# A two-layer attention and feed-forward kernel on 8 cores: the convolution's left tap goes to GpSimd, the absolute maximum to one reduction over eight chunks

## The chip, the cores and the metric

The kernel runs on all 8 cores of one Trainium2 chip. Each core does its own half of one batch element (2048 of 4096 positions) and shares nothing with the others. The metric is the device time of the slowest core in microseconds.

## The reference, cut to what matters

```python
x = layernorm(x + attn(x))            # gated linear recurrence, products 1024x1024
x = layernorm(x + ffn(x))

def act_quant(x):                     # per position
    scale = 127 / clip(max(abs(x), axis=-1), 1e-5)
    return clip(round(x * scale), -128, 127) / scale

def ffn(x):
    h = einsum(act_quant(x), weight_quant(w1))       # 1024 -> 4096
    h = depthwise_conv1d(h, conv_w, conv_b)          # 3 taps along the positions
    h = silu(h)
    return einsum(act_quant(h), weight_quant(w2))    # 4096 -> 1024
```

The weights `w1` and `w2` are quantized to -1, 0, 1. `act_quant(h)` needs the largest absolute value over all 4096 channels of a position before any of them can be quantized.

## The kernel before, in words

Stage b does the attention layer, the first layer norm (a "ladder" of small operations for each of 17 tiles of 128 positions, `dve_tile`, `act_tile`, `pool_tile`) and the quantization of both weight matrices. Stage c does the feed-forward layer, which the change touches. The last three ladder tiles run inside the first 33 steps of stage c.

Stage c works on NG = 8 groups of GW = 256 positions, each in NP = 16 pieces of 256 channels. Step `i` is piece `p = i % 16` of group `L = i // 16`. Every engine runs its own hand-written loop over the steps; semaphores alone tie them together, and each engine takes its instructions in the written order. In step `i`, before the change:

- TensorE (`pe_stage_c`, L813): at p = 5 two small products that broadcast the quantization scales of group q = L - 1 into `ps_s` (L821); then `pe_m1` (L788), 16 products of 258 columns into one of two PSUM buffers `ps_m1`; then `pe_m2` for two half units of the second product (L769), 8 products of 512 columns into the two banks of `ps_o`, 26 steps behind the first product; at p = 10 the dequantization scales of the next group (L801); at p = 4 the transposes of the maxima (L843) into `ps_t`.
- VectorE (`dve_stage_c`, L1200): at p = 5 `dve_mx` (L1136 to L1142, scales from the transposed maxima); at p in QUANT_AT `dve_quant` (L1153, `hact` times `ps_s` to int16); `dve_evict` (L1126, PSUM to `hpre`); `dve_conv` of step i - 1 (left taps L1107, right taps L1115, each two instructions of 256 positions); `dve_max` of step i - 2 (L1170, running maximum in `rmax2`); an output half when one is ready (`dve_o_half`, L1187); a piece of the ladder (L991 to L1021).
- ScalarE (`act_stage_c`): `act_tap` (L1440, middle tap and bias into `sc_a`), `act_silu` of step i - 1 (L1451 SiLU into the ring `hact` of 48 chunks, L1455 Abs of it into `habs`), `act_cast` (L1462, int16 to bf16 `hq_b`), the output tiles' squares and normalization (L1469, L1474), ladder pieces.
- GpSimd (`pool_stage_b`, `pool_stage_c`): the ladder's columns and one addition of 1024 a tile (L1527 to L1572), the cast of the second weight pass (L1588, in stage b), and after all of these the columns of the output tiles (L1597 to L1612).
- SyncE: loads of weights and activations, residual loads and output stores.

The second PSUM buffer lets TensorE write piece n once piece n - 2 is evicted. An output tile of 128 positions takes 8 steps; TensorE may reuse a bank of `ps_o` when VectorE has taken its half (wait on `o_ev`). VectorE's eviction of piece n waits until the taps have read piece n - 2.

Of the kernel before, what the change touches and what calls it, by code (L numbers as in the profile page):

```python
# [14 lines left out]
OP = mybir.AluOpType  # L15
# [20 lines left out]
NU = 32  # L36
# [13 lines left out]
MXP = 4  # L50
# [4 lines left out]
NSTEP = M2_STEP + NP * NG + 3  # L55
# [96 lines left out]
def build_nc():  # L152
# [140 lines left out]
    habs = [at("tern", f"habs{i}", [128, 2 * GW]) for i in range(2)]  # L293
    rmax2 = at("tern", "rmax2", [128, 2 * GW])
    rmax = at("tern", "rmax", [128, GW])
# [510 lines left out]
    def pe_stage_c(pe):  # L806
# [6 lines left out]
        for i in range(M2_STEP + NP * NG + 1):  # L813
            L, p = divmod(i, NP)
            q, u = L - 1, i - M2_STEP
            if p == MXP + 1 and 0 <= q < NG:
# [8 lines left out]
            if L < NG:  # L825
                pe_m1(pe, L, p)
# [291 lines left out]
    def dve_evict(v, L, p):  # L1118
# [13 lines left out]
    def dve_mx(v, q):  # L1132
# [3 lines left out]
        v.tensor_reduce(ac[:, 0:2], ps_t[:, 0:GW].rearrange("p (c t) -> p c t", c=2),  # L1136
                        AX, OP.max).then_inc(mx_v, 1)
# [53 lines left out]
    def dve_stage_c(v):  # L1191
# [8 lines left out]
        for i in range(NSTEP):  # L1200
            L, p = divmod(i, NP)
            q = L - 1
            if p == MXP + 1 and 0 <= q < NG:
                dve_mx(v, q)
            if p in QUANT_AT and 0 <= q < NG:
                dve_quant(v, q, QUANT_AT[p])
            if i < NP * NG:
                dve_evict(v, L, p)
            if 1 <= i <= NP * NG:
                dve_conv(v, i - 1)  # L1210
            if 2 <= i <= NP * NG + 1:
                dve_max(v, *divmod(i - 2, NP))

# [535 lines left out]
```

## Time and profile before

| | us |
|---|---|
| median of 3 runs | 1220.99 (1220.83 to 1223.44) |
| span of the profiled execution, slowest core (core 7) | 1220.9 |
| spans of the 8 cores | 1210.8 to 1220.9 |
| first to last eviction of the first product (stage c's steps 0 to 127) | 662.7 to 1158.6 |

The profile is that of core 7. An engine's busy time counts instructions at work; a busy TensorE is not one at its peak, as matmuls are pipelined. In a timeline an instruction that is held up after its issue shows a longer duration, and the start-to-start distance of two instructions is a little shorter than the duration, since they overlap. A wait is put down to what came last.

### The profile page before, as it was taken

What the parts mean: (1) busy time and instruction counts of PE and PEld (TensorE: products, weight loads), DVE (VectorE), ACT (ScalarE), POOL (GpSimd) and SP (SyncE); (2) the same over time, 40 slices, a digit from 0 to 9 for tenths busy, and PEclk for the clock granted to TensorE, in tenths of its full rate; (3) what the DMA queues carried; (4) which work ended last, traced back from release to release, by engine and by line L of the source; (5) the groups of instructions that cost most, each with busy time, mean ns of one, the idle gap of its engine ahead of it and who ended that gap; (6) DMA issues with size and microseconds to landing.
All of it is one profiled execution on the core that took longest, in us unless ns stands there. A gap on an engine that the chain in (4) does not pass through costs nothing.

```text
span 1220.9 us, 26330 instructions; the slowest of 8 cores (1210.8 to 1220.9 us)
## 1 busy us (share of the span) xinstructions
PE 1103.6 (90%) x8622; PEld 846.2 (69%) x8622; DVE 811.3 (66%) x1502; ACT 792.7 (65%) x1248; POOL 229.5 (19%) x375
## 2 busy tenths in 40 slices
PE   5978999999999899899999665889999999999986
PEld 4457888988888788888887444556565656565633
DVE  4227554342526547466653998989898989898950
ACT  4147548586754747558463876978686878787842
POOL 0024012011212535354341111000000000000011
PEclk9899999999999999999999987999999999999999
DMA  8578768777653866776659210212021211210101
GB/s 249 174 224 271 227 186 249 211 242 244 211 182 89 238 186 203 245 227 230 170 193 259 83 53 28 53 36 61 36 61 36 60 37 43 55 35 36 35 35 69
DMA packets 85302, 169.74 MB, mean 139 GB/s; under 512 B 31796, under 2 KB 48855, under 8 KB 85168
## 3 DMA queue, kind: packets, MB, share of 16 engines
q1 hardware_dynamic: 77520, 146.60, 40.1%
q10 hardware_dynamic: 7648, 21.47, 5.1%
q8 instruction: 70, 1.15, 0.4%
q14 instruction: 64, 0.52, 0.1%
HBM read 138.41 MB, written 29.64 MB: 138 GB/s over the span
## 4 chain that ended last, share of the span: by engine, by line
PE 56%; DVE 15%; issue 13%; ACT 8%; DMA 3%; DVEq 1%; SPq 1%; POOL 1%; ACTq 1%; POOLq 0%
PE ps_a L714 10%; PE ps_a L715 10%; PE ps_a L716 10%; PE ps_o L769 8%; PE ps_m L788 7%; DVE hpre L1126 3%; DVE sc_a L1107 3%; DVE rmax L1170 2%; DVE sc_a L1115 2%; DMA stream<-w1t_f 2%; PE ps_a L684 2%; PE ps_a L686 2%; PE ps_a L685 2%; ACT sc_a L1440 1%; PE ps_tr L591 1%
## 5 line engine op out<-in xcount | busy, mean ns | idle before, releaser
L788 PE MATMUL ps_m<-r1qg,w1q 128*128 128x258 bf16 x2048 | 255.7, 280 | 27.9 <-DVE hpre L1126 27.9
L788 PEld LDWEIGHTS ps_m<-r1qg,w1q 128*128 128x128 fp8e4 x2048 | 202.5, 100 | 82.2 <-issue 34.3
L769 PE MATMUL ps_o<-w2q,hq_b 128*128 128x512 fp8e4 x1024 | 242.4, 381 | 13.7 <-DVE o_t L1187 10.6
L769 PEld LDWEIGHTS ps_o<-w2q,hq_b 128*128 128x128 bf16 x1024 | 98.5, 98 | 121.3 <-issue 27.7
L1440 ACT ACTIVATE sc_a<-hpre,s_convb,s_cw 128x256 f32<-128x256 f32 x256 | 139.0, 590 | 59.4 <-DVE hpre L1126 56.3
L714 PE MATMUL ps_a<-X_hi,Wout_hi 128*128 128x256 bf16 (+1 forms) x448 | 123.5, 276 | 12.4 <-DVE X_lo L1081 12.4
L715 PE MATMUL ps_a<-X_lo,Wout_hi 128*128 128x256 bf16 (+1 forms) x448 | 123.6, 276 | 0.0
L716 PE MATMUL ps_a<-X_hi,Wout_lo 128*128 128x256 bf16 (+1 forms) x448 | 123.2, 275 | 0.0
L715 PE MATMUL ps_a<-X_lo,Win_hi 128*128 128x256 bf16 (+1 forms) x448 | 122.0, 272 | 0.0
L715 PE MATMUL ps_a<-pB_l,WD_hi 128*128 128x256 bf16 (+1 forms) x448 | 122.0, 272 | 0.0
L714 PE MATMUL ps_a<-pB_h,WD_hi 128*128 128x256 bf16 (+1 forms) x448 | 122.0, 272 | 0.0
L714 PE MATMUL ps_a<-X_hi,Win_hi 128*128 128x256 bf16 (+1 forms) x448 | 121.9, 272 | 0.0
L716 PE MATMUL ps_a<-X_hi,Win_lo 128*128 128x256 bf16 (+1 forms) x448 | 121.7, 272 | 0.0
L716 PE MATMUL ps_a<-pB_h,WD_lo 128*128 128x256 bf16 (+1 forms) x448 | 121.6, 272 | 0.0
L1107 DVE SCALAR_TENSOR_TENSOR sc_a<-hpre,s_cw,sc_a 128x256 f32<-128x256 f32 x256 | 115.4, 490 | 0.8 <-ACT sc_a L1440 0.8
L1115 DVE SCALAR_TENSOR_TENSOR sc_a<-hpre,s_cw,sc_a 128x256 f32<-128x256 f32 x256 | 111.7, 476 | 0.3
L1088 DVE SCALAR_TENSOR_TENSOR zS<-ps_a,s_boutc,zS 128x256 f32<-128x256 f32 (+1 forms) x64 | 30.3, 483 | 114.9 <-PE ps_a L716 105.6
L1126 DVE SCALAR_TENSOR_TENSOR hpre<-ps_m,dqs 128x516 f32<-128x516 f32 x128 | 88.0, 688 | 23.6 <-PE ps_m L788 22.8
L1451 ACT ACTIVATE hact<-sc_a 128x512 f32<-128x512 f32 x128 | 79.9, 625 | 35.4 <-DVE sc_a L1115 34.4
L1455 ACT ACTIVATE habs<-hact 128x512 f32<-128x512 f32 x128 | 80.6, 630 | 19.5 <-ACT hact L1451 1.3
L1588 POOL CAST tb<-tk 128x1024 fp8e4<-128x1024 int16 x64 | 74.5, 1164 | 98.3 <-DVE tk L1031 68.7
L1153 DVE SCALAR_TENSOR_TENSOR hq_i<-hact,ps_s 128x1024 int16<-128x1024 f32 x64 | 77.4, 1213 | 10.5 <-PE ps_s L821 9.3
(173 smaller groups left out, 2071.2 us busy)
## 6 DMA issues: line engine op xcount, KB each, us to landing
stream<-w1t_f SPq DMA_DIRECT2D x64, 512.0 KB, 7.1
stream<-w2t_f SPq DMA_DIRECT2D x64, 512.0 KB, 5.4
stream<-xo_fm SPq DMA_DIRECT2D x16, 520.0 KB, 6.6
stream<-xq_fm SPq DMA_DIRECT2D x16, 520.0 KB, 4.8
xtm<-x_tm ACTq DMA_DIRECT2D x16, 512.0 KB
r_hbm<-ab ACTq DMA_DIRECT2D x16, 512.0 KB
o_t<-r_hbm SPq DMA_DIRECT2D x16, 512.0 KB, 3.3
out_tm<-o_t SPq DMA_DIRECT2D x16, 512.0 KB, 2.6
```

What stands on the lines that cost most here:

```text
L714: pe.matmul(od, W_hi[ph][:, wc:wc + 128], mh, start=(k == 0), stop=False)
L715: pe.matmul(od, W_hi[ph][:, wc:wc + 128], ml, start=False, stop=False)
L716: mm = pe.matmul(od, W_lo[ph][:, wc:wc + 128], mh, start=False, stop=(k == 7 and ph != 1))
L769: mm = pe.matmul(ps_o[:, nh * 512:(nh + 1) * 512], hq_b[g % 2][:, c * GW + si * 128:c * GW + si * 128 + 128], w2q[:, c * H + nh * 512:c * ...
L788: mm = pe.matmul(ps_m1[n % 2][:, i * 512:i * 512 + HW], w1q[:, c * DH + m * 128:c * DH + m * 128 + 128], r1qg[L % 2][:, c * RQW + 1:c * RQ ...
L1107: v.scalar_tensor_tensor(sa, h[:, 0:GW], s_cw[:, m:m + 1], sa, OP.mult, OP.add).then_inc(conv_c, 1)
L1115: v.scalar_tensor_tensor(sa, h[:, 2:2 + GW], s_cw[:, 64 + m:65 + m], sa, OP.mult, OP.add).then_inc(conv_d, 1)
L1126: v.scalar_tensor_tensor(hpre[n % 2][:].rearrange("p (c t) -> p c t", c=2), ps_m1[n % 2][:].rearrange("p (c t) -> p c t", c=2)[:, :, 0:HW] ...
L1153: v.scalar_tensor_tensor(hq_i[J % 2][:].rearrange("p (c t) -> p c t", c=4), hact[:, c0:c0 + 1024].rearrange("p (c t) -> p c t", c=4), 1.0, ...
L1440: a.activation(sc_a[n % 2][:, i * GW:(i + 1) * GW], hpre[n % 2][:, i * HW + 1:i * HW + 1 + GW], AF.Identity, bias=s_convb[:, m:m + 1], sca ...
L1451: a.activation(hact[:, c0:c0 + 2 * GW], sc_a[n % 2][:], AF.Silu).then_inc(conv_s, 1)
L1455: a.activation(habs[n % 2][:], hact[:, c0:c0 + 2 * GW], AF.Abs).then_inc(h_abs, 1)
```

## The change

GpSimd takes the left tap: two multiplies into a tile of its own (`t_left`) and one addition of 512 onto `sc_a` in every step (`pool_conv`), ahead of the output columns and the ladder's operations, which now stand in one loop of steps. VectorE keeps the right taps, at the end of its step, behind a wait for GpSimd's addition. The Abs pass on ScalarE and the running maximum are gone; after every fourth step VectorE reduces eight chunks of `hact` (2048 elements, read with a step of 256 elements, that is 1 KiB) with the absolute value applied, and after the fourth block combines the four blocks to two halves. TensorE transposes four blocks, not two, at p = 3, and the scale broadcast stands at p = 5 behind that step's first product. `dve_evict` now comes first in VectorE's step. The output tiles' normalization is one step later.

```diff
@@
-MXP = 4
+MXP = 3
@@ pe_stage_c
-            if p == MXP + 1 and 0 <= q < NG:
+            if L < NG:
+                pe_m1(pe, L, p)
+            if p == MXP + 2 and 0 <= q < NG:
                 pe.wait_ge(mx_v, 3 * q + 2)
...
-            if L < NG:
-                pe_m1(pe, L, p)
...
-                pe.wait_ge(h_max, (NP + 1) * (q + 1))
+                pe.wait_ge(h_max, 5 * (q + 1))
...
-                for si in range(2):
-                    tr = pe.transpose(ps_t[:, si * 128:(si + 1) * 128],
-                                      rmax[:, si * 128:(si + 1) * 128], s_idf[:])
+                for b in range(4):
+                    tr = pe.transpose(ps_t[:, b * 128:(b + 1) * 128],
+                                      rmax2[:, b * 128:(b + 1) * 128], s_idf[:])
@@ dve_conv
+        v.wait_ge(conv_c, n + 1)
         for i in range(2):
...
-            v.wait_ge(conv_a, k + 1)
-            v.scalar_tensor_tensor(sa, h[:, 0:GW], s_cw[:, m:m + 1], sa, OP.mult, OP.add
-                                   ).then_inc(conv_c, 1)
...
             v.scalar_tensor_tensor(sa, h[:, 2:2 + GW], s_cw[:, 64 + m:65 + m], sa, OP.mult,
                                    OP.add).then_inc(conv_d, 1)
@@ dve_evict
             v.wait_ge(conv_a, 2 * (n - 1))
+            v.wait_ge(conv_l, 2 * (n - 1))
             v.wait_ge(conv_d, 2 * (n - 1))
@@ dve_max
-            v.tensor_tensor(rmax2[:], rmax2[:], habs[n % 2][:], op=OP.max
-                            ).then_inc(h_max, 1)
...
+    def dve_max(v, L, b):
+        n = NP * L + 4 * b + 3
+        c0 = ((n - 3) % (RING // 2)) * 2 * GW
+        r = rmax4[:, b * GW:(b + 1) * GW]
+        v.wait_ge(conv_s, n + 1)
...
+        v.tensor_reduce(r, hact[:, c0:c0 + 8 * GW].rearrange("p (c t) -> p t c", c=8), AX,
+                        OP.max, apply_absolute_value=True).then_inc(h_max, 1)
+        if b == 3:
+            v.wait_ge(h_max, 5 * L + 4)
+            v.scalar_tensor_tensor(rmax2[:], rmax4[:, 0:2 * GW], 1e-5,
+                                   rmax4[:, 2 * GW:4 * GW], OP.max, OP.max
+                                   ).then_inc(h_max, 1)
@@ dve_stage_c
+            if i < NP * NG:
+                dve_evict(v, L, p)
             if p == MXP + 1 and 0 <= q < NG:
                 dve_mx(v, q)
+            if i - 2 in range(3, NP * NG, 4):
+                dve_max(v, *divmod((i - 2) // 4, 4))
             if p in QUANT_AT and 0 <= q < NG:
                 dve_quant(v, q, QUANT_AT[p])
-            if i < NP * NG:
-                dve_evict(v, L, p)
-            if 1 <= i <= NP * NG:
-                dve_conv(v, i - 1)
-            if 2 <= i <= NP * NG + 1:
-                dve_max(v, *divmod(i - 2, NP))
...
             if i < LADDER_STEPS:
                 dve_tile(v, NSLOT + i)
+            if 1 <= i <= NP * NG:
+                dve_conv(v, i - 1)
@@ act_silu
-        a.wait_ge(conv_s, n + 1)
-        if n >= 2:
-            a.wait_ge(h_max, (NP + 1) * ((n - 2) // NP) + (n - 2) % NP + 1)
-        a.activation(habs[n % 2][:], hact[:, c0:c0 + 2 * GW], AF.Abs).then_inc(h_abs, 1)
@@ act_stage_c
-            tn, r = divmod(i - M2_STEP - 10, 8)
+            tn, r = divmod(i - M2_STEP - 11, 8)
@@ GpSimd
+    def pool_conv(gp, n):
+        p = n % NP
+        t = t_left[0]
+        gp.wait_ge(h_ev, n + 1)
+        if n >= 1:
+            gp.wait_ge(conv_c, n)
+        for i in range(2):
+            m = 2 * p + i
+            gp.tensor_scalar(t[:, i * GW:(i + 1) * GW], hpre[n % 2][:, i * HW:i * HW + GW],
+                             s_cw[:, m:m + 1], None, OP.mult).then_inc(conv_l, 1)
+        gp.wait_ge(conv_l, 2 * n + 2)
+        gp.wait_ge(conv_a, 2 * n + 2)
+        gp.tensor_tensor(sc_a[n % 2][:], sc_a[n % 2][:], t[:], op=OP.add
+                         ).then_inc(conv_c, 1)
...
+        for i in range(NSTEP):
+            if i < NP * NG:
+                pool_conv(gp, i)
+            tn, r = divmod(i - M2_STEP - 9, 8)
+            if r == 0 and 0 <= tn < 2 * NG:
+                pool_o_mean(gp, tn)
+            tn, r = divmod(i - M2_STEP - 10, 8)
+            if r == 0 and 0 <= tn < 2 * NG:
+                pool_o_scale(gp, tn)
+            if i < LADDER_STEPS:
+                pool_tile(gp, NSLOT + i)
```

## Rows read from the trace of the kernel before

**Rows 1.** The page's part 1: busy time of each engine.
```profile
PE 1103.6 (90%) x8622; PEld 846.2 (69%) x8622; DVE 811.3 (66%) x1502; ACT 792.7 (65%) x1248; POOL 229.5 (19%) x375
```

**Rows 2.** Windows: start:end, length, busy time by engine, granted clock, DMA share, GB/s.
```profile
662.72:717.45 54.73, 36.63 (x301) 28.79 (x299) 52.58 (x104) 41.83 (x69) 7.43 (x15) 0.97 0.36 106
717.45:765.47 48.02, 29.11 (x200) 21.47 (x200) 42.10 (x79) 34.17 (x55) 7.09 (x14) 0.79 0.09 34
765.47:1158.57 393.10, 367.63 (x2473) 242.76 (x2474) 366.71 (x739) 307.45 (x503) 31.94 (x88) 0.99 0.15 44
```

**Rows 3.** Waits of TensorE: total us, times, longest.
```profile
PE ps_s L821 <- DVE acol L1142: 24.4, 8, 9.1
PE ps_o L769 <- DVE o_t L1187: 10.6, 22, 1.5
```

**Rows 4.** Windows, as rows 2, of two whole rounds of 16 steps.
```profile
1001.30:1063.39 62.09, 58.55 (x399) 38.87 (x398) 58.10 (x118) 48.07 (x80) 4.87 (x14) 1.00 0.15 42
1063.39:1125.05 61.66, 58.12 (x397) 38.68 (x396) 58.00 (x118) 48.24 (x80) 4.88 (x14) 1.00 0.11 41
```

**Rows 5.** Timeline around steps 63 and 64: start, us, engine, line, operation.
```profile
905.65 1.94 PE L788 MATMUL ps_m<-r1qg,w1q 128*128 128x258 bf16 x16
...
907.42 1.89 PE L769 MATMUL ps_o<-w2q,hq_b 128*128 128x512 fp8e4 x8
...
907.89 1.21 DVE L1153 SCALAR_TENSOR_TENSOR hq_i<-hact,ps_s 128x1024 int16<-128x1024 f32 x1
...
909.02 0.69 DVE L1126 SCALAR_TENSOR_TENSOR hpre<-ps_m,dqs 128x516 f32<-128x516 f32 x1
909.15 1.94 PE L788 MATMUL ps_m<-r1qg,w1q 128*128 128x258 bf16 x16
...
909.62 0.87 DVE L1107 SCALAR_TENSOR_TENSOR sc_a<-hpre,s_cw,sc_a 128x256 f32<-128x256 f32 x2
...
910.41 0.88 DVE L1115 SCALAR_TENSOR_TENSOR sc_a<-hpre,s_cw,sc_a 128x256 f32<-128x256 f32 x2
...
911.20 0.69 DVE L1170 TENSOR_TENSOR rmax<-rmax,habs 128x512 f32<-128x512 f32 x1
...
911.80 0.69 DVE L1126 SCALAR_TENSOR_TENSOR hpre<-ps_m,dqs 128x516 f32<-128x516 f32 x1
```

**Rows 6.** Lines by form, VectorE and TensorE: busy us, mean ns, idle before.
```profile
L1187 DVE SCALAR_TENSOR_TENSOR o_t<-ps_o,acol,o_t 128x512 f32<-128x512 f32 x32 | 23.6, 745 | 24.0 <-PE ps_o L769 24.0
...
L1016 DVE TENSOR_REDUCE lc<-ab 128x1 f32<-128x1024 f32 x16 | 19.4, 1213 | 0.9 <-ACT ab L1344 0.9
...
L1136 DVE TENSOR_REDUCE acol<-ps_t 128x2 f32<-128x256 f32 x8 | 3.3, 413 | 4.3 <-PE ps_t L843 4.3
...
L843 PE MATMUL ps_t<-s_idf,rmax 128*128 128x128 f32 x16 | 3.3, 291 | 0.0
```

**Rows 7.** Lines by form, GpSimd.
```profile
L1588 POOL CAST tb<-tk 128x1024 fp8e4<-128x1024 int16 x64 | 74.5, 1164 | 98.3 <-DVE tk L1031 68.7 <-DMA w1q_hbm<-tb 21.7 <-DMA w2q_hbm<-tb 7.8
...
L1527 POOL TENSOR_TENSOR xtm<-xtm,s_betb 128x1024 f32<-128x1024 f32 x16 | 37.7, 2358 | 45.5 <-DMA xtm<-x_tm 45.5
...
L1599 POOL TENSOR_SCALAR tcl<-tcl 128x1 f32<-128x1 f32 x16 | 3.5, 221 | 2.6 <-POOL tcl L1597 2.6
```

**Rows 8.** Timeline of GpSimd and VectorE, at three places where both work.
```profile
485.82 1.28 DVE L1009 SCALAR_TENSOR_TENSOR t_s<-t_s,lc,xtm 128x1024 f32<-128x1024 f32 x1
...
486.10 1.90 POOL L1588 CAST tb<-tk 128x1024 fp8e4<-128x1024 int16 x1 [1.43 <-DVE tk L1031]
...
499.20 1.04 POOL L1588 CAST tb<-tk 128x1024 fp8e4<-128x1024 int16 x1 [2.32 <-DMA w1q_hbm<-tb]
...
499.29 1.21 DVE L1016 TENSOR_REDUCE lc<-ab 128x1 f32<-128x1024 f32 x1
...
726.70 2.34 POOL L1527 TENSOR_TENSOR xtm<-xtm,s_betb 4x1024 f32<-4x1024 f32 x1
...
726.91 2.80 DVE L1107 SCALAR_TENSOR_TENSOR sc_a<-hpre,s_cw,sc_a 128x256 f32<-128x256 f32 x2
```

More of the change, by code:

```diff
@@ L54 @@
 M2_STEP = NP + M2P
-NSTEP = M2_STEP + NP * NG + 3
+NSTEP = M2_STEP + NP * NG + 4
 RQW = 384
@@ L292, in build_nc @@
     sc_a = [at("stream", f"sc_a{i}", [128, 2 * GW]) for i in range(2)]
-    habs = [at("tern", f"habs{i}", [128, 2 * GW]) for i in range(2)]
     rmax2 = at("tern", "rmax2", [128, 2 * GW])
-    rmax = at("tern", "rmax", [128, GW])
+    rmax4 = at("tern", "rmax4", [128, 4 * GW])
+    t_left = [at("tern", "t_left0", [128, 2 * GW])]
     hq_b = [at("mid", "hq_b0", [128, 32 * GW], BF16), at("z", "hq_b1", [128, 32 * GW], BF16)]
@@ L368, in build_nc @@
     conv_a = sem("conv_a")
+    conv_l = sem("conv_l")
     conv_c = sem("conv_c")
@@ L1573, in pool_tile, with pool_unit @@
                              op=OP.mult).then_inc(lad_g, 1)
+    def pool_unit(gp, slot):
+        u = tern_at(slot - 1)
+        if u and u[0] == "t2":
+            k = (u[1] - 1) * NU + u[2]
+            wait_used(gp, *u)
+            if k >= 4:
+                gp.wait_ge(tb_st[k % 4], 16 * (k // 4))
+            gp.tensor_copy(tb[k % 4][:], tk[k % 2][:], saturate=False
+                           ).then_inc(t2_cast, 1)
     def pool_stage_b(gp):
@@ L1579, in pool_stage_b @@
         gp.wait_ge(c_late, 16 * NLATE)
-        for slot in range(LOOP_SLOT, NSLOT + LADDER_STEPS):
+        for slot in range(LOOP_SLOT, NSLOT):
             pool_tile(gp, slot)
-            u = tern_at(slot - 1)
-            if u and u[0] == "t2":
-                k = (u[1] - 1) * NU + u[2]
-                wait_used(gp, *u)
-                if k >= 4:
-                    gp.wait_ge(tb_st[k % 4], 16 * (k // 4))
-                gp.tensor_copy(tb[k % 4][:], tk[k % 2][:], saturate=False
-                               ).then_inc(t2_cast, 1)
@@ new lines, in pool_stage_b @@
+            pool_unit(gp, slot)
+    def pool_conv(gp, n):
[12 more added lines that the diff above has]
+                         ).then_inc(conv_c, 1)
@@ new lines, in pool_o_mean @@
+    def pool_o_mean(gp, tn):
+        c, b = tcl[tn % 2], OC * tn
+        gp.wait_ge(o_ev, 2 * tn + 2)
+        if tn >= 2:
+            gp.wait_ge(o_nrm, tn - 1)
+        gp.tensor_tensor(c[:, 3:4], c[:, 0:1], c[:, 1:2], op=OP.add).then_inc(o_col, 1)
+        gp.wait_ge(o_col, b + 1)
+        gp.tensor_scalar(c[:, 4:5], c[:, 3:4], -1.0 / H, None, OP.mult
+                         ).then_inc(o_col, 1)
+        gp.wait_ge(o_col, b + 2)
+        gp.tensor_tensor(c[:, 5:6], c[:, 4:5], c[:, 4:5], op=OP.mult).then_inc(o_col, 1)
@@ new lines, in pool_o_scale @@
+    def pool_o_scale(gp, tn):
+        c, b = tcl[tn % 2], OC * tn
+        gp.wait_ge(o_sq, tn + 1)
+        gp.tensor_scalar(c[:, 6:7], c[:, 2:3], 1.0 / H, EPS, OP.mult, OP.add
+                         ).then_inc(o_col, 1)
+        gp.wait_ge(o_col, b + 4)
+        gp.tensor_tensor(c[:, 7:8], c[:, 6:7], c[:, 5:6], op=OP.subtract
+                         ).then_inc(o_col, 1)
+        gp.wait_ge(o_col, b + 5)
+        gp.tensor_tensor(c[:, 8:9], c[:, 7:8], s_mhalf[:], op=OP.pow).then_inc(o_col, 1)
+        gp.wait_ge(o_col, b + 6)
+        gp.tensor_tensor(c[:, 9:10], c[:, 4:5], c[:, 8:9], op=OP.mult
+                         ).then_inc(o_col, 1)
@@ new lines, in pool_stage_c @@
+    def pool_stage_c(gp):
+        gp.wait_ge(t2_cast, 2 * NU)
+        for i in range(4):
+            gp.wait_ge(tb_st[i], 16 * 2 * NU // 4)
+        gp.wait_ge(cw_v, 1)
+        for i in range(NSTEP):
[9 more added lines that the diff above has]
+                pool_tile(gp, NSLOT + i)
```

58 lines of the change are left out of this document (8 added, 50 removed).

## The prediction

> **What bounds the kernel now.** I read the busy shares first: TensorE is busy for 90% of the span, VectorE for 66% [rows 1]. An average over stages with different limits says little, so I cut the span by the first and last evictions of the first product, the part that the change touches [rows 2]. The attention before 662.7 us and the tail after 1158.6 us keep their instructions. Between them lie three stretches of step n = 0 to 127. In steps 0 to 15 (54.7 us) VectorE is busy 52.6 and TensorE 36.6: VectorE bounds. Steps 16 to 25 (48.0 us) hold VectorE at 42.1 and a mean granted clock of 0.79, between TensorE's levels of 1.2 and 2.4 GHz: inside it TensorE stands idle for 9.1 us before the first scale broadcast [rows 3]. Steps 26 to 127 take 393.1 us, or 3.89 a step, with both engines above 93%.
>
> Two whole rounds of 16 steps at full clock show the balance [rows 4]: 62.09 and 61.66 us, TensorE busy 58.5 and 58.1, VectorE 58.1 and 58.0. One step shows how [rows 5]. TensorE's product starts recur after 3.50 us where nothing stops it (905.65, 909.15; of it 1.75 for the first product, 1.75 for the second, which starts at 907.42), so 16 steps cost 56.0 and the small transposes and broadcasts the other 2. VectorE's shortest step is 2.79 us: eviction 0.60, two left taps 0.79, two right taps 0.79, running maximum 0.60, all start to start. A quantization adds 1.13 (907.89 to 909.02), every second step. Steps of 3.9 therefore follow VectorE, steps of 2.79 work off the backlog. What a round lacks to TensorE's 58.2 is waiting: TensorE waits 24.4 us in 8 times for the scale that VectorE makes from the maxima (9.1 in the first, (24.4 - 9.1) / 7 = 2.2 in each other), and 10.6 us for the output halves [rows 3].
>
> **VectorE after the change.** Off go 32 left taps a round at 0.395 (12.6 us) [rows 5], 16 maxima at 0.60 (9.6) and the folding of their halves (some 0.4). On come four reductions over 2048 elements, one combining instruction of 512 (0.6) and a longer reduction of the transposed maxima (0.3). The reduction does not occur before; the nearest rows reduce 1024 contiguous elements in 1.213 us and 256 in 0.413 [rows 6], a slope of 1.04 ns. So 2048 take an estimated 1.213 + 1024 x 1.04 = 2.28 us, about 2.2 start to start. The lower end is that; the upper, since here each element lies 1 KiB from the last, is the slowest rate an elementwise row shows, GpSimd's 2.36 us for 1024 [rows 7], or 4.7. I take 2.2, being the same operation. Sum: 58.1 - 22.6 + 8.8 + 0.9 = 45.2 us a round, 2.8 a step. VectorE leaves the critical path.
>
> The Trainium skill's SBUF — State Buffer (Specifications) gives 16-byte lines that want two hits each for full bandwidth, and its Vector Engine (DVE) Microarchitecture Reference (Measured stream behaviour on trn2) 1.73 ns a column with one source hopping at every element. By that the reduction would take an estimated 3.6 us and the time would be near 1201. No row here strides so; it is a rival below.
>
> **ScalarE** loses one Abs of 0.6 us a step and was busy 48 of 62 us [rows 4], so this is worth nothing directly: it stood at 3.0 us a step, under TensorE's 3.5, and a round would gain nothing from ScalarE unless that were passed.
>
> **GpSimd after the change** is what can spoil it. It had 4.9 us of work a round [rows 4]. Each step now issues two multiplies of 256 and an add of 512. A 128x1 operation takes 0.22 and the one-input cast of 1024 takes 1.04 at best (1.164 mean), a slope of 0.8 ns, so a multiply is 0.43. The two-input add of 1024 takes 2.36, a slope of 2.1 ns, so 512 take 1.28. With 0.15 us to see its own semaphore a step costs 2.3 (estimates from [rows 7]). Bounds on a multiply: 0.22, and 0.76 at the add's slope.
>
> Does it run beside VectorE? The trace says not always [rows 8]. GpSimd's add starts at 726.70 and runs 2.34; VectorE's two left taps, both operands in SBUF, start at 726.91 and take 2.80 in place of 0.87. The other way, a cast issued at 486.10 under a two-operand instruction takes 1.90 in place of 1.04. But a reduction at 499.29 beside a cast keeps 1.21 and 1.04. So right taps (two SBUF operands) exclude GpSimd; eviction, quantization (one operand in PSUM) and the new reduction should not. The blocked cast ended at 488.00, only 0.90 after the instruction before it (485.82 + 1.28 = 487.10). So the fixed part overlaps, and a right tap should hold GpSimd for its 256 elements alone, 0.27 by the slope above, or 0.54 a step.
>
> This is milder than the rule in the Trainium skill (SBUF — State Buffer, SBUF: two separate sides), by which the winner keeps the pair of ports for the whole instruction. By it the right taps would hold GpSimd for 0.87 a step [rows 5], and the first 16 steps about 5 us more than below, giving some 1192.
>
> GpSimd per step: 2.3 + 0.54 + 0.3 (the old column operations) = 3.1, below 3.5. VectorE's wait for the add is covered too: the add of step n is ready about 0.7 + 2.3 + 0.5 = 3.5 us after eviction n starts, and the right taps of n come after eviction n+1, at 3.5 + 0.6. That cover is thin, 0.6 us. If it goes, the right taps slip, then SiLU and the next evictions; TensorE tolerates this for about one step, as it has two PSUM buffers.
>
> **The scale broadcast** is moved: transposes at place 3 (four, not two), broadcast at place 5 behind that step's first product. Block 3 of the maxima is reduced at place 1, so the transposes find it ready. VectorE's scale work of some 1.2 us runs during place 4's second product and place 5's first (3.5 us). The wait of 2.2 us a round goes; two more transposes of 0.29 cost 0.6 [rows 6]. What is late next is the output half at place 9: eviction 0.6, reduction 2.2, quantization 1.13 and the half itself 0.75 [rows 6] end 4.7 us after the first product, and TensorE wants that PSUM bank at 1.75 + 0.88 + 1.75 = 4.4. Price 0.3, and with jitter 0.7. At place 1 no quantization stands before it and it ends at 3.55, in time.
>
> **Sum.** Rounds: from 393.1 / 101 x 16 = 62.3 to TensorE's busy 58.2 + 0.6 + 0.7 = 59.5, 2.8 us a round, 6.3 rounds: 18 us. Steps 16 to 25: VectorE's 42.1 loses 10 pairs of left taps (7.9) and 10 maxima (6.0), gains three reductions (6.6): 35; GpSimd needs 28 + 7.1 [rows 2] = 35; the 9 us stall goes. I take 36, saving 12. Steps 0 to 15: VectorE 52.6 - 12.6 - 8.4 + 6.6 = 38, but GpSimd 16 x 2.3 + 7.4 [rows 2] = 44, plus up to 8.6 of exclusion; with its order (its ladder operations wait for VectorE and ScalarE in line with the taps) I take 52, saving 3. Tail: half of the last round's 2.2 at the broadcast, 1, as nothing paces it there. The normalization moves one step later, and with it SyncE's store and the residual load queued behind it; the load is due some 12 steps on, about 40 us. The number of DMAs is the same. ScalarE's SiLU now waits for the block's reduction of 24 steps before, long done; the eviction waits also for GpSimd's multiplies of two steps before, done unless GpSimd is the bound. Together 34 us. Off the profiled execution's 1220.9, which stands 0.1 below the median of 1220.99: **1187 us**.
>
> **Rivals.** *Strided reduction* (chance 0.25). At the midpoint of its bounds, 3.5 us, the output half ends at 4.9 at place 1 and 6.0 at place 9, costing 2 more a round (13 us), and little more in steps 0 to 25, where GpSimd bounds equally: 1201. At 4.7 it is 1220. For it: no row shows such a read. Against: a reduction writes little and is one stream.
>
> *GpSimd close to the bound* (0.12). Exclusion by whole instructions gives 2.3 + 0.87 + 0.3 = 3.5 a step, multiplies of 0.76 give 2.95 + 0.54 + 0.3 = 3.8. The first leaves no slack, some 1200. The second makes rounds of 61 and steps 0 to 25 of 26 x 3.5 + 14.5 = 105: 8 gained, 2 lost, 1214. I write 1209.
>
> *Slower: GpSimd is the new bound* (0.08). Both at once: 2.95 + 0.87 + 0.3 = 4.1 a step. It decides from 3.89 a step, the pace of today. 101 x 4.1 = 414 and 26 x 3.8 + 14.5 = 113 against 393 and 103: 1252. For it: the row where VectorE lost 1.9 us to one GpSimd add [rows 8].
>
> *More than forecast* (0.10): exclusion rarely met, steps 0 to 15 down to 44 and no jitter: 1176.
>
> *The stall only moves* (0.05): the change does not do what its new order says, and the broadcast still waits 2.2 a round: 14 come back, 1201.
>
> **The numbers.** The forecast has 0.40, its own range 1180 to 1196. The rivals have 0.60. The range 1173 to 1213 takes in the strided case except its worst end, most of the near-bound case and most of the better one; left out are the slower case and slivers, under 0.2. Faster by over 0.2% (2.4 us, about what a measurement can tell): forecast, better case, most of the strided and near-bound cases, 0.89; within 0.2%: 0.03; slower 0.08.
>
> **What would show it.** Right: rounds of 58.5 to 60 us with TensorE above 97%, VectorE near 45 a round; the broadcast waiting for nothing; reductions at 2.3; GpSimd at 2.3 to 2.8 a step and right taps now and then stretched by up to 1.1. Wrong: reductions of 3.5 or more with output halves as TensorE's releaser (strided); VectorE's right taps waiting for GpSimd's add while TensorE waits for evictions (GpSimd bound); steps 0 to 15 no shorter than 54 would put GpSimd's price above mine.

## The result: slower, and the profile after

The changed kernel took 1297.72 us (median of 4 runs, 1295.9 to 1299.12) beside 1221.79 for the kernel before: 1.0617 times its time, 95% interval 1.0598 to 1.0636. The forecast was 1187, the range 1173 to 1213. I was wrong in sign, and every time in the range is too low.

The stage stretched everywhere. The first 26 steps (first eviction at 664.25 us, the 27th at 780.88) took 116.6 us for 102.8 before, the other 102 (to the last eviction at 1229.74) 448.9 for 393.1 [rows 2]. A round of 16 steps at TensorE's pace shows it best. Page part 1, then the windows view of a round (eviction to eviction; time in the window, then busy time by engine):

```profile
span 1297.6 us, 26055 instructions; the slowest of 8 cores (1286.2 to 1297.6 us)
PE 1135.1 (87%) x8638; PEld 863.7 (67%) x8638; DVE 796.1 (61%) x1150; ACT 714.7 (55%) x1120; POOL 645.6 (50%) x759
```
```profile
879.67:951.61 71.94, 62.01 (x400) 40.98 (x398) 55.63 (x74) 38.44 (x63) 56.91 (x63) 0.93 0.14 41
```

71.9 us a round for 62 [rows 4]. No engine is full, though VectorE, forecast at 45, has 55.6, and GpSimd, forecast at some 50 with its pauses, is busy for 56.9 without them. Waits of TensorE, to set against [rows 3]:

```profile
PE ps_o L769 <- DVE o_t L1176: 64.7, 15, 5.9
PE ps_m L788 <- DVE hpre L1118: 38.9, 19, 5.3
...
PE ps_s L823 <- DVE acol L1135: 4.6, 1, 4.6
```

The wait for the scales is nearly gone, as forecast (24.4 in 8 times before, 4.6 once). In its place TensorE waits 64.7 us for output halves. In the round above it waits for nothing else, twice, at place 1 and at place 9 (the round's timeline; start, length, and in brackets the wait before it):

```profile
885.76 1.40 PE L769 MATMUL ps_o<-w2q,hq_b 128*128 128x512 fp8e4 x4 [4.45 <-DVE o_t L1176]
...
921.94 1.87 PE L769 MATMUL ps_o<-w2q,hq_b 128*128 128x512 fp8e4 x4 [5.48 <-DVE o_t L1176]
```

Together 9.93 us, all that TensorE is idle (71.94 - 62.01). The rest of the round's growth is its own work, 62.0 us at a granted clock of 0.93 for 58.5 at 1.00. The groups view says which operations are longer than I had priced them (mean ns, then the idle time before them and its releasers):

```profile
L1588 POOL TENSOR_SCALAR t_left<-hpre,s_cw 128x256 f32<-128x256 f32 x256 | 262.3, 1035 | 81.2 <-DVE hpre L1118 71.0 <-POOL sc_a L1592 10.0
L1592 POOL TENSOR_TENSOR sc_a<-sc_a,t_left 128x512 f32<-128x512 f32 x128 | 166.7, 1302 | 31.7 <-POOL t_left L1588 24.4 <-ACT sc_a L1428 5.6 <-DVE hpre L1118 1.8
...
L1106 DVE SCALAR_TENSOR_TENSOR sc_a<-hpre,s_cw,sc_a 128x256 f32<-128x256 f32 x256 | 142.5, 597 | 44.1 <-POOL sc_a L1592 43.5
L1160 DVE TENSOR_REDUCE rmax<-hact 128x256 f32<-128x2048 f32 x32 | 117.6, 3674 | 3.5 <-ACT hact L1440 1.9 <-issue 0.2
```

The multiply takes 1.04 us in the mean for a forecast 0.43, the reduction 3.67 for 2.28. The timeline of plain steps and one with a reduction (start, length, engine, line) shows what each does:

```profile
1014.47 1.10 DVE L1106 SCALAR_TENSOR_TENSOR sc_a<-hpre,s_cw,sc_a 128x256 f32<-128x256 f32 x2 [0.38 <-POOL sc_a L1592]
...
1014.52 2.12 POOL L1588 TENSOR_SCALAR t_left<-hpre,s_cw 128x256 f32<-128x256 f32 x2 [0.17 <-POOL sc_a L1592]
...
1016.85 1.27 POOL L1592 TENSOR_TENSOR sc_a<-sc_a,t_left 128x512 f32<-128x512 f32 x1 [0.21 <-POOL t_left L1588]
...
1018.23 1.10 DVE L1106 SCALAR_TENSOR_TENSOR sc_a<-hpre,s_cw,sc_a 128x256 f32<-128x256 f32 x2 [0.73 <-POOL sc_a L1592]
...
1018.29 2.12 POOL L1588 TENSOR_SCALAR t_left<-hpre,s_cw 128x256 f32<-128x256 f32 x2 [0.17 <-POOL sc_a L1592]
...
1018.82 1.94 PE L788 MATMUL ps_m<-r1qg,w1q 128*128 128x258 bf16 x16
...
1021.98 1.10 DVE L1106 SCALAR_TENSOR_TENSOR sc_a<-hpre,s_cw,sc_a 128x256 f32<-128x256 f32 x2 [1.84 <-POOL sc_a L1592]
...
1023.20 0.70 DVE L1118 SCALAR_TENSOR_TENSOR hpre<-ps_m,dqs 128x516 f32<-128x516 f32 x1
...
1024.02 3.65 DVE L1160 TENSOR_REDUCE rmax<-hact 128x256 f32<-128x2048 f32 x1
...
1027.79 0.69 DVE L1164 SCALAR_TENSOR_TENSOR rmax<-rmax 128x512 f32<-128x512 f32 x1
...
1028.39 0.74 DVE L1176 SCALAR_TENSOR_TENSOR o_t<-ps_o,acol,o_t 128x512 f32<-128x512 f32 x1
...
1029.29 1.56 PE L769 MATMUL ps_o<-w2q,hq_b 128*128 128x512 fp8e4 x4 [4.17 <-DVE o_t L1176]
```

In these plain steps GpSimd never waits for another engine. Its period is 1018.29 - 1014.52 = 3.77 us: 2.12 for the pair of multiplies, 0.21, 1.27 for the sum, 0.17. Already above TensorE's 3.5. In the reduction's step VectorE is away for 3.65 us, the combining instruction and the output half stand behind it, and TensorE waits 4.17 us for that half's PSUM bank. The block also starts late: that step's first product, begun at 1018.82, ended at 1020.76, but VectorE came to its eviction only at 1023.20, behind right taps that had waited 1.84 us for GpSimd's sum. Two causes in one queue, then, and each had to be tried alone.

### The profile page after: what moved, and what is told of

It is laid out like the page before. It is cut to its first block, busy times and chain, and to the rows that moved or that the text cites. A ratio compares the mean times of both kernels' runs of the same rounds, so it can differ in the third digit from the quotient of the medians.

```text
span 1297.6 us, 26055 instructions; the slowest of 8 cores (1286.2 to 1297.6 us)
## 1 busy us (share of the span) xinstructions
PE 1135.1 (87%) x8638; PEld 863.7 (67%) x8638; DVE 796.1 (61%) x1150; ACT 714.7 (55%) x1120; POOL 645.6 (50%) x759
## 4 chain that ended last, share of the span: by engine, by line
PE 56%; POOL 14%; issue 10%; DVE 10%; ACT 7%; DMA 2%; ACTq 1%; DVEq 0%; POOLq 0%; SPq 0%
PE ps_a L714 10%; PE ps_a L715 10%; PE ps_a L716 10%; PE ps_o L769 8%; POOL t_left L1588 7%; PE ps_m L788 7%; POOL sc_a L1592 4%; DVE sc_a L1106 3%; DVE rmax L1160 2%; PE ps_a L684 2%; PE ps_a L685 2%; PE ps_a L686 2%; DVE hq_i L1146 2%; ACT sc_a L1428 1%; PE ps_tr L591 1%
## 5 line engine op out<-in xcount | busy, mean ns | idle before, releaser
L769 PE MATMUL ps_o<-w2q,hq_b 128*128 128x512 fp8e4 x1024 | 252.8, 392 | 67.8 <-DVE o_t L1176 64.7
L788 PE MATMUL ps_m<-r1qg,w1q 128*128 128x258 bf16 x2048 | 275.5, 293 | 38.9 <-DVE hpre L1118 38.9
L1588 POOL TENSOR_SCALAR t_left<-hpre,s_cw 128x256 f32<-128x256 f32 x256 | 262.3, 1035 | 81.2 <-DVE hpre L1118 71.0
L788 PEld LDWEIGHTS ps_m<-r1qg,w1q 128*128 128x128 fp8e4 x2048 | 213.4, 105 | 104.3 <-issue 47.5
L1440 ACT ACTIVATE hact<-sc_a 128x512 f32<-128x512 f32 x128 | 80.3, 627 | 211.9 <-DVE sc_a L1106 211.8
L1592 POOL TENSOR_TENSOR sc_a<-sc_a,t_left 128x512 f32<-128x512 f32 x128 | 166.7, 1302 | 31.7 <-POOL t_left L1588 24.4
L1106 DVE SCALAR_TENSOR_TENSOR sc_a<-hpre,s_cw,sc_a 128x256 f32<-128x256 f32 x256 | 142.5, 597 | 44.1 <-POOL sc_a L1592 43.5
L1160 DVE TENSOR_REDUCE rmax<-hact 128x256 f32<-128x2048 f32 x32 | 117.6, 3674 | 3.5 <-ACT hact L1440 1.9
```

Of the source, the lines that this page charges most:

```text
L769: mm = pe.matmul(ps_o[:, nh * 512:(nh + 1) * 512], hq_b[g % 2][:, c * GW + si * 128:c * GW + si * 128 + 128], w2q[:, c * H + nh * 512:c * ...
L788: mm = pe.matmul(ps_m1[n % 2][:, i * 512:i * 512 + HW], w1q[:, c * DH + m * 128:c * DH + m * 128 + 128], r1qg[L % 2][:, c * RQW + 1:c * RQ ...
L1106: v.scalar_tensor_tensor(sa, h[:, 2:2 + GW], s_cw[:, 64 + m:65 + m], sa, OP.mult, OP.add).then_inc(conv_d, 1)
L1160: v.tensor_reduce(r, hact[:, c0:c0 + 8 * GW].rearrange("p (c t) -> p t c", c=8), AX, OP.max, apply_absolute_value=True).then_inc(h_max, 1)
L1588: gp.tensor_scalar(t[:, i * GW:(i + 1) * GW], hpre[n % 2][:, i * HW:i * HW + GW], s_cw[:, m:m + 1], None, OP.mult).then_inc(conv_l, 1)
L1592: gp.tensor_tensor(sc_a[n % 2][:], sc_a[n % 2][:], t[:], op=OP.add).then_inc(conv_c, 1)
```

## Experiments

The experiments ran on four chips, on which the kernel before took a median of 1221.7 (e1 to e4), 1219.0 (e5 to e8), 1221.8 (e9 to e11) and 1225.8 us (e12). A difference between kernels of two of these groups carries up to 7 us of that; each ratio is to the kernel before on the same chip. Medians of the kernels:

| maximum | left tap on VectorE | left tap on GpSimd |
|---|---|---|
| Abs and running maximum, last in the step | 1200.6 (e5) | 1280.9 (e7) |
| block reduction, read contiguously | 1232.0 (e6) | 1264.6 (e1) |
| block reduction, read with a 1 KiB step | 1287.5 (e4) | 1297.7 (the change) |

### e1_contig and e6_dve_contig: the reduction without its stride

```diff
-        v.tensor_reduce(r, hact[...].rearrange("p (c t) -> p t c", c=8), AX,
+        v.tensor_reduce(r, hact[...].rearrange("p (t c) -> p t c", c=8), AX,
```

The maxima are then taken over the wrong elements, in the same number. e6 also has the left taps back on VectorE.

> The changed kernel with its reduction reading contiguous elements (the eight that are maximized together are neighbours, so the maxima are over wrong elements and the output differs; the count of 2048 elements and all else stay). Theory R (the strided reduction of 3.67 us, 32 of them, holds evictions and output halves back, and this is the loss): the reduction falls to 2.3 us, a round of 16 steps from 71.9 to about 66, the time from 1297.7 to about 1255. Theory G (GpSimd's 3.77 us a step is the loss, the reductions only fill its time): the rounds stay above 70, the time above 1285. If both bind, GpSimd's own 65.3 us a round is the floor under R's number.

> The changed kernel with the left tap back on VectorE and the reduction reading contiguous elements (maxima over wrong elements). VectorE has 58.2 us of work a round, as much as before. If the size of the reduction's block is what holds the rest back (theory R), shortening it by 1.4 us gains as much here as with GpSimd at work, 33 us: 1287 to about 1254. If work sums alone decide, rounds come to about 60 and the time to 1205 to 1215.

e1 took 1264.58 (ratio 1.0346, 1.0323 to 1.037), e6 1231.96 (1.0103, 1.0077 to 1.0129). The view by tile of e1 and of the change (ns min/median/max):

```profile
L1160 DVE TENSOR_REDUCE rmax<-hact x32: 2274/2285/2287, 684.4 to 1205.5; 128x256 f32<-128x2048 f32 x32
```
```profile
L1160 DVE TENSOR_REDUCE rmax<-hact x32: 3592/3674/3742, 684.7 to 1237.9; 128x256 f32<-128x2048 f32 x32
```

Contiguous, it takes 2.285 us: my price of 2.28, made from [rows 6], was that of a contiguous read. The stride alone adds 1.39 us, 61%. It is worth 33 us with the left tap on GpSimd and 55.5 us with it on VectorE, for 32 x 1.39 = 44 us of VectorE's time. Both missed their numbers: e1 came 10 us above what the reduction alone was to give, with rounds of 66 to 68 us, near the 65.3 of GpSimd's own steps; e6 fell between its two. The table also says that even the contiguous block costs 31 us against the running maximum where VectorE has the left taps (e6 against e5; the two differ in the place of the maximum as well).

### e4_left_dve: the left tap back on VectorE

```diff
-            if i < NP * NG:
-                pool_conv(gp, i)
```

`dve_conv` is that of the kernel before again, both taps; the reduction keeps its stride.

> The changed kernel with the left tap back on VectorE, the strided reduction kept. VectorE then has 9.7 + 25.3 + 15.4 + 9.0 + 3.0 + 1.4 = 63.8 us a round. Theory R alone: the blocks of 3.67 now stand in an even fuller queue, the time stays at 1290 or above. Theory G alone: the time falls to 1221 or below. Both: rounds of 65 to 68, 1240 to 1265.

1287.48 us (ratio 1.054, 1.0509 to 1.0571). Windows of a round of e4 and of e6:

```profile
942.06:1012.72 70.66, 61.89 (x400) 40.70 (x399) 64.59 (x105) 38.34 (x63) 3.79 (x14) 0.93 0.14 41
```
```profile
919.84:983.16 63.32, 59.21 (x397) 39.49 (x396) 59.12 (x105) 38.22 (x63) 3.91 (x14) 0.97 0.16 45
```

This is near what the reductions alone were to give (1290 or more), far from 1240 to 1265 for both causes. With GpSimd down to 3.8 us a round, e4's VectorE is busy for 64.6 us of 70.7: four reductions of 3.67 with the combining cost more than the sixteen maxima they replace, 58.1 - 10 + 14.7 + 0.9 = 63.7 against 58.1. Without the stride it is 59.1, about the old sum, and the round is still 63.3. There the lump itself costs: TensorE waits 27.5 us for output halves, against 2.1 in e5 (e6 first).

```profile
PE ps_o L769 <- DVE o_t L1184: 27.5, 21, 2.6
```
```profile
PE ps_o L771 <- DVE o_t L1189: 2.1, 4, 0.8
```

### e2_imm: a constant in place of the weight column

```diff
-                             s_cw[:, m:m + 1], None, OP.mult).then_inc(conv_l, 1)
+                             0.25, None, OP.mult).then_inc(conv_l, 1)
```

This leaves the left tap's weights out.

> The changed kernel with GpSimd's two multiplies by a constant in place of the per-channel column (the left tap's weights are left out). It measures what the multiply of 256 f32 costs without the pointer scalar: 0.43 us if the column is what makes it 0.93, 0.93 if GpSimd's f32 multiply itself is that slow. Theory G: if it falls to 0.43, a GpSimd step falls from 3.77 to 2.8 and the time below 1265. Theory R: the time stays within 10 us of 1297.7, since the reductions still block. If the multiply stays at 0.93, neither is tested and the time stays.

1277.66 us (ratio 1.0463, 1.0444 to 1.0483). Left tile by tile, e2 first:

```profile
L1588 POOL TENSOR_SCALAR t_left<-hpre x256: 839/849/2677, 661.2 to 1212.3; 128x256 f32<-128x256 f32 x128
```
```profile
L1588 POOL TENSOR_SCALAR t_left<-hpre,s_cw x256: 912/926/2746, 665.1 to 1233.6; 128x256 f32<-128x256 f32 x128
```

The column explains 0.08 us of the multiply's 0.93; the rest is the operation itself. The time was to stay if the multiply did, and it did not: 128 pairs, each 2 x 0.077 us shorter in the median, are 19.7 us, and the kernel became 20.1 us shorter. The near equality proves little, since in the mean, holdups counted, a multiply went from 1.035 to 0.913 us, 31 us in all. What it shows is that GpSimd's chain is on the path that sets the time; e1 shows the same of the reductions.

### e3_runmax, e8_red_last and e7_pool_oldmax: where the maximum stands

e3 has the change's GpSimd part and the Abs and running maximum of before, placed where the change puts the reduction. e7 is e3 with the maximum last in the step; e8 is the change with the reduction moved there:

```diff
-            if i - 2 in range(3, NP * NG, 4):
-                dve_max(v, *divmod((i - 2) // 4, 4))
...
             if 1 <= i <= NP * NG:
                 dve_conv(v, i - 1)
+            if i - 2 in range(3, NP * NG, 4):
+                dve_max(v, *divmod((i - 2) // 4, 4))
```

> The changed kernel with the maximum as before (Abs on ScalarE, running maximum of 512 elements each step, two transposes), left tap still on GpSimd. Theory R alone: GpSimd would not bind, and the time falls below the kernel before, to 1190 to 1200. Theory G alone: it stays near 1290. Both: the rounds fall to GpSimd's 16 x 3.77 + 5 = 65.3, the time to about 1250, still slower than before.

> All of the change's work, with the strided reduction last in VectorE's step, behind quantization, output half and right taps. If its cost is what it delays inside its step (the output halves that TensorE waits 64.7 us for), that wait goes and the time falls by 30 us or more, to 1245 to 1265, where GpSimd's 65.3 us a round is the floor. If any place is as bad, since the next eviction waits behind the block all the same, the time stays at 1290 to 1305.

> Left tap on GpSimd, maximum as before but last in VectorE's step, so that it does not wait for a fresh Abs. Theory G: GpSimd's 3.77 us in each plain step and its 2.5 us of columns for each output tile make rounds of 65 and 1235 to 1250. Theory R alone: 1190 to 1205. The difference to the run with the new order alone is the price of the left tap on GpSimd.

e3 took 1309.99 (ratio 1.0725, 1.0691 to 1.0758), above all that was expected, and tells little: VectorE waited 113.5 us for Abs passes that it now asked for too early in the step, an error of my placing. e8 took 1292.38 (1.059, 1.0558 to 1.0623), with 53.7 us of waits for output halves still: placed last, the block delays the next eviction and half instead. Placing does not cure it (the second case expected). e7, free of both faults, took 1280.87 (1.0501, 1.0472 to 1.0531): the left tap alone, 80 us over e5, where GpSimd's own steps were to give 1235 to 1250. Its timeline:

```profile
1008.62 1.26 POOL L1600 TENSOR_TENSOR sc_a<-sc_a,t_left 128x512 f32<-128x512 f32 x1 [0.21 <-POOL t_left L1596]
...
1010.06 2.48 POOL L1596 TENSOR_SCALAR t_left<-hpre,s_cw 128x256 f32<-128x256 f32 x2 [0.17 <-POOL sc_a L1600]
...
1010.35 0.88 DVE L1108 SCALAR_TENSOR_TENSOR sc_a<-hpre,s_cw,sc_a 128x256 f32<-128x256 f32 x2 [2.19 <-POOL sc_a L1600]
```

GpSimd follows itself here with no wait for another engine; its pair of multiplies, 1.83 us where nothing disturbs it (at 1006.58), takes 2.28 to 2.48 beside taps and maxima. VectorE's taps wait 133.4 us in 102 times for the sum. A round is 68.5 us, 4.3 a step.

### e5_order and e11_tile_last: the order alone

e5 has both taps and the old maximum on VectorE, and of the change only its order: eviction first in VectorE's step, transposes at place 3, broadcast at place 5 behind the first product, the later normalization, the ladder's pieces ahead of the taps and GpSimd's one loop.

```diff
-            if p == MXP + 1 and 0 <= q < NG:
+            if L < NG:
+                pe_m1(pe, L, p)
+            if p == MXP + 2 and 0 <= q < NG:
...
+            if i < NP * NG:
+                dve_evict(v, L, p)
```

> Only the new order: left tap on VectorE and Abs with the running maximum as in the kernel before, but VectorE's eviction first and its running maximum last in a step, transposes at place 3, broadcast at place 5 behind the first product. If the moved broadcast is a gain by itself (its stall of 2.2 us a round and 9.1 in the first round goes), rounds fall from 62.3 to 59.5 to 60.5 and the time to 1195 to 1208. If the new order itself carries part of the loss, for instance by late SiLUs or output halves, it is 1221 or more.

1200.55 us (ratio 0.9855, 0.9816 to 0.9895), within what a gain by the moved broadcast was to give. Rounds of 58.15 us (907.14 to 965.29), VectorE busy for 57.48 of it; steps 26 to 127 took 365.4 us for 393.1 before. Only the first 26 grew, to 108.1 from 102.8. In e5 the ladder's pieces stand ahead of the taps; e11 puts them last:

```diff
-            if i < LADDER_STEPS:
-                dve_tile(v, NSLOT + i)
...
             if 2 <= i <= NP * NG + 1:
                 dve_max(v, *divmod(i - 2, NP))
+            if i < LADDER_STEPS:
+                dve_tile(v, NSLOT + i)
```

> As e5_order, but the pieces of the first exchange's ladder stand behind the taps and the maximum of their step, as in the kernel before. Theory: the 5 us that e5 lost in its first 26 steps (108.1 for 102.8) are these pieces ahead of the taps; with them last the 26 steps take 100 to 103 us and the time is 1190 to 1196 us. Rival: the loss is that of the new place of the maximum, the 26 steps stay at 107 to 109 us and the time at 1200 us.

1190.63 us (ratio 0.9756, 0.9725 to 0.9786); the first 26 steps took 99.1 us (evictions at 659.82 and 758.96), the rest 365.4 again. That is what the theory asked, and a little more. This version beats both kernels: the one before by 31 us, the change by 107.

### e10_one_mult, e9_half and e12_no_link: length, port or link

e10 is e7 with one multiply of two tensors for the pair; its result is the same. e9 is e11 with GpSimd taking the left tap of one of the two chunks only (a multiply and a sum of 256).

```diff
-        for i in range(2):
-            gp.tensor_scalar(t[...], hpre[...], s_cw[:, m:m + 1], None, OP.mult)
+        gp.tensor_tensor(t[...], hpre[...][:, :, 0:GW],
+                         s_cw[:, 2 * p:2 * p + 2, None].to_broadcast([128, 2, GW]),
+                         op=OP.mult).then_inc(conv_l, 2)
```

> As e7_pool_oldmax, but the two multiplies of 256 by a column are one multiply of 512 of two tensors, the column broadcast along the row; the result is the same. Theory G: the multiply takes about as long as the addition of the same shape, 1.27 to 1.30 us, so GpSimd needs 1.27 + 0.20 + 1.27 + 0.17 = 2.9 us a step and 0.3 to 0.6 of exclusion, 3.2 to 3.5 in place of 4.08; the rounds fall from 68.5 to 58 to 61 us, the time from 1281 to 1200 to 1225 us. Rival X (the wait for GpSimd's link and the exclusion, not its length): 1260 us or more.

> GpSimd takes the left tap of one of the two chunks of a step only (one multiply of 256, one addition of 256), VectorE that of the other; the maximum is the old Abs and running maximum, last in the step. Theory G (the time is set by what GpSimd does a step, 4.08 us in e7): GpSimd now needs about 0.93 + 0.21 + 0.74 + 0.17 = 2.05 us a step and stands well under the 3.5 us of TensorE, so the rounds are TensorE's again, 58 to 59 us, and the time is 1185 to 1205 us. Rival X (any GpSimd link in the chain of taps, or the exclusion from the port, costs time whatever its length): rounds of 62 us and more, 1215 to 1260 us.

e10 took 1255.56 (ratio 1.028, 1.0259 to 1.0302), between the two theories, 4 us from the rival's. The new multiply takes 1.04 us in the median for all 512 products, where the pair of 256 took 1.83 at best, and GpSimd is busy for 43.7 us of a round of 65.5: its load no longer bounds, and yet the kernel is 55 us above e5, to which it is equal but for the left tap (65 above e11, which has the ladder's pieces last besides). The windows view of the tile of sums says where VectorE's gain went (busy time and count on VectorE first; a round of e10, a round of e11, whose taps are as long as e5's):

```profile
965.39:1030.90 65.51, 25.80 (x32) 27.11 (x49) 22.21 (x16) 0.97 0.16 45
```
```profile
946.70:1004.56 57.86, 26.64 (x64) 26.69 (x49) 1.00 0.19 51
```

Thirty-two right taps take VectorE as long as the sixty-four taps of e11. The timeline of e10 shows one pair:

```profile
982.39 2.41 DVE L1108 SCALAR_TENSOR_TENSOR sc_a<-hpre,s_cw,sc_a 128x256 f32<-128x256 f32 x2
...
983.26 1.26 POOL L1600 TENSOR_TENSOR sc_a<-sc_a,t_left 128x512 f32<-128x512 f32 x1 [0.20 <-POOL t_left L1594]
```

The pair, 0.88 us undisturbed, takes 2.41: its second tap waits out GpSimd's sum. VectorE's time is spent, and besides, taps and SiLU come later. To part the two, e12 keeps both GpSimd instructions, in size and place, but lets no tap wait for the sum, and leaves the left tap out of the result. The eviction's wait for the product of two steps before stays; in the trace it never ends last. The edit against e10:

```diff
-        v.wait_ge(conv_c, n + 1)
+        v.wait_ge(conv_a, 2 * n + 2)
...
-        gp.tensor_tensor(sc_a[n % 2][:], sc_a[n % 2][:], t[:], op=OP.add
+        gp.tensor_tensor(t[:], t[:], t[:], op=OP.add
```

> As e10_one_mult, but nothing waits for the sum of GpSimd: its second instruction adds the product to itself (same size, same moment) and the right taps of VectorE wait for the middle taps alone. This leaves the left tap out of the output; every other instruction and its size stay. In e10 the 32 right taps of a round took 25.8 us, as long as the 64 taps of e11_tile_last together (26.6), VectorE waited 41 us for GpSimd's sum, and the time was 1255.6 for 1190.6. Theory P (the shared port: a right tap that meets an instruction of GpSimd waits it out, whoever uses the result): the right taps still take 0.8 us and more each, rounds 62 to 66 us, 1230 to 1256 us. Theory L (the link: product, sum and tap are one chain and the taps come late): the rounds fall to TensorE's 58 us and the time to 1186 to 1200 us, with the taps' length little changed by itself.

1212.56 us (ratio 0.9897, 0.9869 to 0.9926). Its VectorE rows, and two of its rounds beside one of e5:

```profile
L1108 DVE SCALAR_TENSOR_TENSOR sc_a<-hpre,s_cw,sc_a 128x256 f32<-128x256 f32 x256 | 197.8, 811 | 3.4 <-ACT sc_a L1433 3.4
L1164 DVE TENSOR_TENSOR rmax<-rmax,habs 128x512 f32<-128x512 f32 x120 | 100.0, 834 | 0.0
```
```profile
883.02:942.29 59.27, 58.03 (x398) 38.58 (x397) 58.72 (x87) 47.66 (x80) 41.46 (x47) 1.00 0.17 50
942.29:1001.14 58.85, 57.84 (x398) 38.62 (x397) 57.69 (x86) 47.52 (x80) 42.14 (x47) 1.00 0.17 51
```
```profile
907.14:965.29 58.15, 57.51 (x399) 38.79 (x397) 57.48 (x119) 47.55 (x80) 5.12 (x14) 1.00 0.17 50
```

Neither theory met its range. The taps stay at 0.81 us with the link gone (0.49 in e5 and e11), and the maximum, 0.68 alone, takes 0.83: the port's part is real. But 43 of e10's 55 us over e5 went with the link (a little of it with the sum itself, 1.23 us in the mean for 1.44). What is left is to be read against e5, since e12 too has the ladder's pieces ahead of the taps: 12 us by the medians, 5 by the ratios, 11 in the steps of the two traces (109.0 against 108.1 in the first 26, 375.7 against 365.4 in the others). The 10 us that the first 26 steps take more than e11's are those of the ladder's place.

So e7's 80 us over e5 fall into 25 for the length of the multiplies (e7 to e10), 43 for the wait for a sum that comes this late (e10 to e12) and 12 for the port and all else (e12 to e5), each to within the few us by which the chips differ.

e9 took 1190.53 (ratio 0.9755, 0.9732 to 0.9779): as e11, and as its theory asked. It has the link and meets the port, so neither costs by its mere presence, only with the length of what hangs on it. With half of the left tap GpSimd costs nothing, and gains nothing, since TensorE is then busy for 57.5 of 57.5 us:

```profile
952.28:1009.81 57.53, 57.53 (x398) 38.80 (x396) 55.25 (x102) 47.23 (x80) 33.87 (x46) 1.00 0.18 52
```

## Why the prediction was wrong

Three steps failed: the price of GpSimd's multiply, the cover for its sum, and the price of the strided reduction with what it delays. A fourth, the exclusion that VectorE suffers, had no price at all.

**GpSimd's multiply** is the first failed step. I priced it at 0.43 us from a one-source cast (0.22 + 256 x 0.8 ns) and gave 0.76 as its upper bound; its median is 0.93, outside my bounds. The cast's slope was that of another operation with an int16 input. The sum of 512 was right (1.28 forecast, 1.27), the pause for its own semaphore near (0.15 forecast, 0.17 and 0.21). So a step is 1.83 + 0.38 + 1.27 = 3.48 (the pair as in e7 where nothing disturbs it) before exclusion and columns, not 2.3.

**Exclusion on GpSimd** was about right: 0.54 forecast a step; 2.12 - 1.83 = 0.29 in the change, 0.45 to 0.65 in e7, where the running maximum meets the multiplies as well. The Trainium skill's rule (SBUF — State Buffer, SBUF: two separate sides), that the winner keeps the ports for the whole instruction, would have made it 0.88 by the pair of taps; here the trace shows less. With 0.3 for the columns the step is 3.77 + 0.3 = 4.1, or 65 us a round: the very 4.1 of my rival "GpSimd is the new bound", which I reached by other terms, gave 0.08 and priced at 1252, 46 us under what came. That it names the pace of GpSimd's steps is in part luck.

**Exclusion on VectorE** I left unpriced, although [rows 8] had a case (2.80 for 0.87) and I expected taps stretched now and then. In e10 it lengthens the right taps from 0.49 to 0.87 us in the mean, which gives back all that the left taps had freed, and e12, with the link gone, is still 12 us over e5 by the medians (5 by the ratios). In this direction the trace agrees with the rule of the Trainium skill (SBUF — State Buffer, SBUF: two separate sides): the second tap that met the sum of 983.26 to 984.52 ended at 984.80, 0.28 behind it.

**VectorE's cover for the sum** (0.6 us) is the second failed step. It failed as I said it might, and by the experiments this wait is the larger part of the left tap's cost: 43 us with the fast multiply (e10 to e12), even at 43.7 us of GpSimd work a round, where the multiply's own length is worth 25. I wrote that TensorE tolerates the slip for about one step, and gave it no price.

**The reduction** is the third failed step. I took 2.2, "being the same operation", though the stride was the one thing that differed; 3.67 lies inside my bounds (2.28 to 4.7). The Trainium skill's Vector Engine (DVE) Microarchitecture Reference (Measured stream behaviour on trn2) gave an estimated 3.6 by its 1.73 ns a column, measured there with a 4 KiB hop at every element; the runs bear it out with 3.67 at 1 KiB, and show 2.285 for the contiguous read. The rival's price was mis-sized as well. I charged it 14 us over the forecast; the stride cost 33 (change against e1) and 55.5 (e4 against e6). The output half at place 9, which I had 0.3 us late (1.6 in the rival), makes TensorE wait 5.4 to 5.6 us, and the one at place 1, which I had in time, 3.7 to 4.5 (my sum there left out the combining instruction of 0.6 that the change puts in that step). The one at place 1 shows why: VectorE is 2.4 us late before its block begins, behind taps that waited for GpSimd (1020.76 to 1023.20 above). I had summed each step from an eviction in time.

**VectorE's sum**, 45.2 us a round, came out at 55.6: the reductions give 4 x (3.67 - 2.2) = 5.9 of it and the stretched taps 32 x (0.597 - 0.485) = 3.6; the last 0.9 I did not trace. **ScalarE** at no price has nothing against it: it is busy for 38.4 us a round where it was 48, and waits 211.8 us for right taps.

**The broadcast** was right in mechanism: its wait fell from 24.4 to 4.6 us. It was worth more than priced, since e5's steps 26 to 127 took 27.7 us less than before where I had 18 with every other gain included. In e11 the order by itself gave 1190.6, 3.6 us from my forecast, with VectorE as full as ever; the nearness is chance, as most of my sum rested on a VectorE relieved. The two moves of work were not needed for any of it: over e5 each alone costs 80 us or more (80.3 and 86.9), and both together 97.2. They do not add up; that both delay the same chain of eviction, taps and output half is my reading of it.

**Steps 0 to 25** I had 15 us shorter by relief of VectorE. They are 13.8 longer. Of these, 5.3 come with the order alone (e5), by the ladder's pieces ahead of the taps, which I had given no price; the rest came with the two moves of work. e11 has these steps 3.7 shorter than before.

What is open: how the link's 43 us (e10 to e12) divide between late SiLU and late evictions, and why the lump costs 31 us when contiguous (e6 against e5) with VectorE's sum about equal. I read the latter as a step's slack against a block of 2.3 us; no run varied the block's size, and e6 also has its maximum in another place than e5 (with the strided block, place was worth 5 us, e8).

## What to carry to other kernels

Price a moved operation from a row of the same operation, engine, type and access pattern; where there is none, the price is a range, and a decision that turns on its middle is no forecast. Moving work to GpSimd put three costs on the path here: its slower instruction, the shared port in both directions, and two more handovers in a chain whose slack must exceed them. The last, left without a price, was the largest (43 of 80 us), and with half the work on GpSimd all three fitted into the slack (e9). A change that reorders and moves work at once should be split: here the order alone brought 18.5 us (31 with the ladder's pieces left where they were), and the two moves of work cost 97 on top.

## What the runs showed of the hardware

- GpSimd multiplied 256 float32 by a column of scalars in 0.93 us and by a constant in 0.85, but 512 by a broadcast second tensor in 1.04. That is 1.8 times as many products in a microsecond.
- VectorE's reduction of 2048 float32 took 2.285 us contiguous and 3.67 with a 1 KiB step between the elements.
- VectorE's taps and GpSimd's instructions held each other up in both directions: a pair of taps took 2.41 us for 0.88 beside a sum of 1.26 us, and a pair of multiplies 2.12 to 2.48 for 1.83 beside taps. The mean tap was 0.49 us without GpSimd's work (e11), 0.87 with it (e10).
- TensorE's mean granted clock was 1.00 of the 2.4 GHz level in the rounds shown of e9 and e11, where it was idle for under 1 us, 0.97 in e6 and e10 (idle 4.1 and 6.4), and 0.93 in the change and e4 (9.9 and 8.8). A round's TensorE work took 62.0 us busy in the change for 58.5 before [rows 4]: to 9.9 us of waiting the change's round adds 3.5 of longer work.
